# One change in three places of a mixer-and-experts kernel: who adds the directions, when the first z loads, how the stores are laid out

**Profiler page.** The page is one execution under the profiler, slowest core; times in us unless marked ns, Lnnn a source line. Parts: engine busy times, 40 slices in busy tenths (PEclk is TensorE's granted clock), DMA queues, the critical chain, the costliest instruction groups (busy, mean ns, idle before and its releaser), DMA issues. The chain is left out here.

```text
span 3853.3 us, 76319 instructions
## 1 busy us (share of the span) xinstructions
PE 3012.2 (78%) x21582; PEld 1974.6 (51%) x21582; DVE 3073.4 (80%) x6959; ACT 2608.0 (68%) x6555; POOL 2676.9 (69%) x2725
## 2 busy tenths in 40 slices
PE   6999976777777777777774677788888877788887
PEld 3667655666666666666662333344334333344333
DVE  4676755999999999999996477777777777777778
ACT  2556646888888888888884466666666666666666
POOL 1333433888888888888887766677677776777766
PEclk8999986555555555555555798999899889998999
DMA  3678675665565656565644121323231321323111
GB/s 155 183 223 239 189 204 151 168 164 165 162 169 162 166 162 166 162 167 163 166 140 172 50 107 58 116 73 117 68 121 64 106 78 61 111 72 121 62 40 38
DMA packets 710721, 506.99 MB, mean 132 GB/s; under 512 B 375317, under 2 KB 672373, under 8 KB 705142
## 3 DMA queue, kind: packets, MB, share of 16 engines
q1 hardware_dynamic: 710262, 501.60, 43.3%
HBM read 312.17 MB, written 188.77 MB: 130 GB/s over the span
## 5 line engine op out<-in xcount | busy, mean ns | idle before, releaser
L1480 ACT ACTIVATE part<-pair,gate 128x128 f32<-128x128 f32 x2304 | 655.0, 370 | 462.6 <-PE pair L1375 257.0
L930 POOL TENSOR_TENSOR rstd<-var,mhalf 96x8 f32<-96x8 f32 x384 | 838.9, 2185 | 146.4 <-DVE var L1096 146.3
L970 PE MATMUL pair<-t_w,shared 55*96 55x96 f32 x8192 | 764.8, 370 | 54.7 <-ACT sv L1020 44.7
L970 PEld LDWEIGHTS pair<-t_w,shared 55*96 55x96 f32 x8192 | 698.4, 254 | 125.6 <-ACT sv L1020 96.1
L1554 POOL TENSOR_TENSOR part<-part 128x256 f32<-128x256 f32 x576 | 417.9, 726 | 434.2 <-ACT part L1480 433.8
L1028 ACT ACTIVATE y_t<-y_t,rstd 96x128 f32<-96x128 f32 x1536 | 508.9, 406 | 229.3 <-POOL rstd L930 225.4
L1695 DVE SCALAR_TENSOR_TENSOR fin<-pair,gate,fin 128x128 f32<-128x128 f32 x1728 | 606.3, 351 | 62.1
L979 PE MATMUL bank<-ident,y_t 96*128 96x96 f32 x1536 | 348.1, 379 | 344.2 <-POOL y_t L939 325.9
L1375 PE MATMUL pair<-ew_hi,tok_hi 128*128 128x512 f16 x1152 | 473.0, 411 | 146.8 <-DVE fin L1695 104.6
L1084 DVE TENSOR_TENSOR y_t<-sv,y_t 96x768 f32<-96x768 f32 x512 | 503.9, 1003 | 68.1 <-ACT sv L1020 54.4
L1091 DVE BATCH_NORM_STATS2 stats<-y_t 96x6 f32<-96x256 f32 x1536 | 534.8, 407 | 0.0
(11 more groups left out here) (248 smaller groups left out, 5892.2 us busy)
## 6 DMA issues: line engine op xcount, KB each, us to landing
shared<-v_tokens SPq DMA_DIRECT2D x768, 96.0 KB
shared<-u_tokens SPq DMA_DIRECT2D x384, 192.0 KB, 2.6
v_tokens<-o_v SPq DMA_DIRECT2D x192, 192.0 KB, 2.5
u_tokens<-o_u SPq DMA_DIRECT2D x192, 192.0 KB, 2.8
z_cols<-zt SPq DMA_DIRECT2D x192, 192.0 KB, 2.8
z_rows<-zt SPq DMA_DIRECT2D x192, 192.0 KB, 2.7
zc<-z_cols SPq DMA_DIRECT2D x8, 4608.0 KB, 14.0
zr<-z_rows SPq DMA_DIRECT2D x64, 576.0 KB, 3.8
```

The source lines that it names most:

```text
L930: nc.gpsimd.tensor_tensor(rstd[0:LINE, n % 3, :, :], var[0:LINE, n % 3, :, :], mhalf[0:LINE, 0:1].unsqueeze(2).to_broadcast([LINE, CH, 2]) ...
L970: mm = nc.tensor.matmul(out[:, :, c, :], v_t[VR * r:VR * r + VK, k % 2, :, o * CB + c], t_w[VR * r:VR * r + VK, o * CB + c, :].rearrange(" ...
L1480: last = nc.scalar.activation(part[:, t % PR, e, :], pair[1][:, t % 2, e * C:(e + 1) * C], ACT.Copy, scale=gate[:, p, t, 4 + e:5 + e])
```

**Old kernel.**

| | before |
|---|---|
| median of three runs | 3855.19 us (3853.12 to 3861.73) |
| the profiled execution | 3855.14 us, span 3853.3 us |
| `project_in` | 0 to about 602 us |
| `mixer` | about 614 us to 2088 us |
| `experts` | from 2088.8 us (its first DMA issue) to the end |
| busy, share of the span | PE 78%, DVE 80%, ACT 68%, POOL 69% |
| DMA packets | 710721, of them 375317 under 512 B |

**Reference program.**

```python
x = x + conv_ref(ln_c(x))          # mixer
t = tokens(x); t = t + ffn_ref(ln_t(t))   # 8 experts, top 2 gated

def conv_ref(x):                   # four directions through one mixer
    seqs = [rows, columns, rows reversed, columns reversed]
    u, v = split(seqs @ W_in.T + b_in)
    u = silu(u)
    v = silu(depthwise_conv_7_taps(v) + dw_b)
    y = u * v
    y = layernorm_over_channels(y) * gamma + beta
    y = y @ W_out.T + b_out
    return 0.25 * (sum of the four directions, each turned back)
```

**Change tried.**

- **Directions.** POOL's `line_sum` is gone. POOL now runs `lines_out`, the scaling of the backward direction that DVE ran. PE's `turn` runs, for each of 4 lines, two plain f32 matmuls against the identity, one per direction, which add in PSUM, in place of one transpose of the sum.
- **First z.** `zc`, `zr` and their semaphores now live in the memory that u and v use in the mixer, and the first loads of both are issued in step 0 of the mixer's last half pass, after the convolution's last read of v and the last read of u. The experts block loads only x at its start.
- **Stores.** The u and v tokens of a chunk are permuted: partition p of the store holds tokens 3p, 3p+1, 3p+2 rather than p, 128+p, 256+p, so each partition writes 1536 B in a row rather than three pieces of 512 B. DVE writes `hf` in the matching permuted order.

```diff
@@ -89,10 +89,14 @@
         psum = [top.enter_context(nc.psum_tensor(f"bank{i}", [128, 512], F32)) for i in range(4)]
         pairs = [top.enter_context(nc.psum_tensor(f"pair{i}", [128, 2, 512], F32)) for i in range(2)]
 
+        shared = keep("shared", [128, N + 2 * HL * C // 2])
+        zc = shared[:, 0:N].rearrange("p (w h) -> p w h", w=W)
+        zr = shared[:, N:N + BN].rearrange("p (n t) -> p n t", n=KC)
+        s_zr = [top.enter_context(nc.semaphore(f"z_rows_loaded_{k}")) for k in range(ZG)]
+        s_zc = top.enter_context(nc.semaphore("z_cols_loaded"))
         inner = ExitStack()
         with inner:
             t_w = inner.enter_context(nc.sbuf_tensor("t_w", [128, C // 2, 2 * HL], F32))
-            shared = inner.enter_context(nc.sbuf_tensor("shared", [128, N + 2 * HL * C // 2], F32))
             v_t = shared[:, 0:VT_SIZE].rearrange("p (a l c) -> p a l c", a=2, l=LINE)
             u_s = shared[:, VT_SIZE:VT_SIZE + US_SIZE].rearrange("p (b l c) -> p b l c", b=US, l=CH)
             x_last = shared[:, 0:N]
@@ -184,6 +188,19 @@
     p0 = k % 2 * HL + n * CH
     src = src[:, p0:p0 + CH, :] if k < 2 else src[p0:p0 + CH, :, :].rearrange("h w c -> w h c")
     sp.dma_start(u_s[0:LINE, n % US, :, :], src).then_inc(s_us[n % US], 16)
+
+
+def load_zr(sp, g, b, k):
+    z_rows, zr, s_zr = g["z_rows"], g["zr"], g["s_zr"]
+    i, h = divmod(b, BPI)
+    a = h * BN + k * ZP * TB
+    sp.dma_start(zr[:, k * ZP:(k + 1) * ZP, :].rearrange("p n t -> p (n t)"), z_rows[i, :, a:a + ZP * TB]
+                 ).then_inc(s_zr[k], 16)
+
+
+def load_zc(sp, g, i):
+    z_cols, zc, s_zc = g["z_cols"], g["zc"], g["s_zc"]
+    sp.dma_start(zc[:, :, :].rearrange("p w h -> p (w h)"), z_cols[i, :, :]).then_inc(s_zc, 16)
 
 
 def project_in(nc, g):
@@ -308,10 +325,10 @@
                 def store(t):
                     i, n = divmod(t, NTB)
                     sp.wait_ge(s_v, t + 1)
-                    sp.dma_start(v_d[i, HALO + n * TB:HALO + (n + 1) * TB, :].rearrange("(j p) c -> p j c", j=TJ),
+                    sp.dma_start(v_d[i, HALO + n * TB:HALO + (n + 1) * TB, :].rearrange("(p j) c -> p j c", j=TJ),
                                  o_v[:, t % OR, :, :]).then_inc(s_out[t % OR], 16)
                     sp.wait_ge(s_u, t + 1)
-                    sp.dma_start(u_d[i, n * TB:(n + 1) * TB, :].rearrange("(j p) c -> p j c", j=TJ),
+                    sp.dma_start(u_d[i, n * TB:(n + 1) * TB, :].rearrange("(p j) c -> p j c", j=TJ),
                                  o_u[:, t % OR, :, :]).then_inc(s_out[t % OR], 16)
 
                 sp.dma_start(win_n[:, :, :], g["w_in"].rearrange("(s o) d -> o s d", s=2)).then_inc(s_w, 16)
@@ -771,7 +788,9 @@
                     dve.wait_ge(s_bc, t + 1)
                     if t >= NHF:
                         dve.wait_ge(s_hl, t - NHF + 1)
-                    nc.vector.tensor_tensor(hf[0:C - 1, t % NHF, :], x_chunk(t)[0:C - 1], pair[t % 2][0:C - 1, 0, 0:TB], ALU.mult
+                    nc.vector.tensor_tensor(hf[0:C - 1, t % NHF, :].rearrange("c (j p) -> c p j", j=TJ),
+                                            x_chunk(t)[0:C - 1].rearrange("c (p j) -> c p j", j=TJ),
+                                            pair[t % 2][0:C - 1, 0, 0:TB].rearrange("c (p j) -> c p j", j=TJ), ALU.mult
                                             ).then_inc(s_hf, 1)
 
                 def u_out(t):
...
@@ -917,6 +935,14 @@
                             load_next_u(*divmod(u, HCH))
                         if z >= 0:
                             store(*divmod(z, HCH))
+                        if hh == NH - 1 and s == 0:
+                            sp.wait_ge(s_conv, NH * NQH)
+                            sp.wait_ge(s_su, NH * HCH)
+                            for k in range(2):
+                                sp.wait_ge(s_zst[k], 16 * 4 * HCH // 2)
+                            load_zc(sp, g, 0)
+                            for k in range(ZG):
+                                load_zr(sp, g, 0, k)
                 for z in range(NH * HCH - 5, NH * HCH):
                     store(*divmod(z, HCH))
                 for k in range(2):
@@ -926,26 +952,27 @@
             def _(pool):
                 def power(at, n):
                     pool.wait_ge(s_mv, at(HCH, n + 1))
-                    after(pool, s_z, at(HCH, n - 2))
+                    after(pool, s_sf, at(HCH, n - 2))
+                    after(pool, s_sb, at(HCH, n - 2))
                     nc.gpsimd.tensor_tensor(rstd[0:LINE, n % 3, :, :], var[0:LINE, n % 3, :, :],
                                             mhalf[0:LINE, 0:1].unsqueeze(2).to_broadcast([LINE, CH, 2]), ALU.pow
                                             ).then_inc(s_r, 1)
 
-                def line_sum(at, k, n):
-                    pool.wait_ge(s_sf, at(HCH, n + 1))
-                    pool.wait_ge(s_sb, at(HCH, n + 1))
+                def lines_out(at, k, n):
+                    pool.wait_ge(s_r, at(HCH, n + 1))
                     p0 = k % 2 * HL + n * CH
-                    y = y_t[0:LINE, p0:p0 + CH, :, :]
-                    nc.gpsimd.tensor_tensor(y[:, :, :, 0], y[:, :, :, 0], y[:, :, :, 1], ALU.add).then_inc(s_z, 1)
+                    y = y_t[0:LINE, p0:p0 + CH, :, 1]
+                    factor = rstd[0:LINE, n % 3, :, 1:2].to_broadcast([LINE, CH, C])
+                    nc.gpsimd.tensor_tensor(y, y, factor, ALU.mult).then_inc(s_sb, 1)
 
                 def half_of(i, k, ahead):
                     at = At(i, k)
                     first = isinstance(i, int) and i == 0 and k == 0
                     for s in range(HCH):
                         if s >= LOUT:
-                            line_sum(at, k, s - LOUT)
+                            lines_out(at, k, s - LOUT)
                         elif not first:
-                            line_sum(at.then(-1), k - 1, s - LOUT + HCH)
+                            lines_out(at.then(-1), k - 1, s - LOUT + HCH)
                         power(at, s)
 
                 half_of(0, 0, 2)
@@ -956,7 +983,7 @@
                 half_of(B - 1, 2, 1)
                 half_of(B - 1, 3, 0)
                 for n in range(HCH - LOUT, HCH):
-                    line_sum(At(B - 1, 3), 3, n)
+                    lines_out(At(B - 1, 3), 3, n)
 
             @block.tensor
             def _(pe):
@@ -973,11 +1000,14 @@
                     mm.then_inc(s_conv, 1)
 
                 def turn(at, k, n):
-                    pe.wait_ge(s_z, at(HCH, n + 1))
                     after(pe, s_zt, at(HCH, n - 3))
+                    pe.wait_ge(s_sf, at(HCH, n + 1))
+                    pe.wait_ge(s_sb, at(HCH, n + 1))
                     for j in range(CH):
-                        mm = nc.tensor.transpose(bank[n % 4][:, j * LINE:(j + 1) * LINE],
-                                                 y_t[0:LINE, k % 2 * HL + n * CH + j, :, 0], ident[0:LINE, 0:LINE])
+                        for d in range(2):
+                            mm = nc.tensor.matmul(bank[n % 4][:, j * LINE:(j + 1) * LINE],
+                                                  y_t[0:LINE, k % 2 * HL + n * CH + j, :, d], ident[0:LINE, 0:LINE],
+                                                  start=(j == 0 and d == 0), stop=(d == 1), skip_group_check=True)
                     mm.then_inc(s_tr, 1)
 
                 def half_of(i, k, ahead):
@@ -1097,21 +1127,10 @@
                                             1.0 / (C * Z_SCALE ** 2), EPS_MIX / Z_SCALE ** 2, ALU.mult, ALU.add
                                             ).then_inc(s_mv, 1)
 
-                def lines_out(at, k, n):
-                    dve.wait_ge(s_r, at(HCH, n + 1))
-                    p0 = k % 2 * HL + n * CH
-                    y = y_t[0:LINE, p0:p0 + CH, :, 1]
-                    factor = rstd[0:LINE, n % 3, :, 1:2].to_broadcast([LINE, CH, C])
-                    nc.vector.tensor_tensor(y, y, factor, ALU.mult).then_inc(s_sb, 1)
-
                 def half_of(i, k, ahead):
                     at = At(i, k)
                     first = isinstance(i, int) and i == 0 and k == 0
                     for s in range(HCH):
-                        if s >= LOUT:
-                            lines_out(at, k, s - LOUT)
-                        elif not first:
-                            lines_out(at.then(-1), k - 1, s - LOUT + HCH)
                         line_stats(at, k, s)
                         for o in groups_of(s):
                             if ahead >= 1:
@@ -1126,8 +1145,6 @@
                 half_of(B - 1, 1, 2)
                 half_of(B - 1, 2, 1)
                 half_of(B - 1, 3, 0)
-                for n in range(HCH - LOUT, HCH):
-                    lines_out(At(B - 1, 3), 3, n)
 
 
 NH = 4 * B
...
@@ -1272,13 +1276,10 @@
 
                 def next_zr(b, k):
                     sp.wait_ge(s_zl, (b - 1) * KC + (k + 1) * ZP)
-                    load_zr(sp, b, k)
-
-                load_zc(sp, 0)
-                for k in range(ZG):
-                    load_zr(sp, 0, k)
```

(14 more changed lines are left out.)

**Estimate beforehand.** DVE was taken as the mixer's tightest engine, with PE's cost hanging on the clock. Mixer change 0, give or take 50 us, early z about 15 us and stores 10 to 15 us saved: 3828 us, 3765 to 3960 in 8 of 10 cases.

**Effect.** Run time went up by 17.2%.

The changed kernel takes 4517.34 us (median of four runs, 4512.71 to 4522.9), the kernel before 3856.78 us in the same rounds: ratio 1.1716, 95% interval 1.1698 to 1.1733. That is 660 us slower. The experts take about as long as before, the mixer does not.

The account below looks back on a forecast made before the run.

Parts of the forecast that it names:

- What bounded the mixer, and what would be next: Mixer steps with convolution, 4.0 us: DVE tightest, busy 15.48 of 16 us; relieved of scaling, ACT's 3.7 us would be next.
- I expect the full clock in most conv steps: Mixer: plain matmuls throughout leave PE no transpose breaks, so clock 1.00 and a convolution step of 3.8 to 4.0 us.
- the price of a record: PE's turn of 16 records: about 0.16 us each at half clock, 2.6 us; at full clock 1.3 to 1.4 us.
- The way to the other side: Mixer clock stays 0.50: step 5.6 instead of 4.0 us, up to 400 us lost; slower given 0.34.
- Early loading of z: Start of the experts: first z arrives 19.77 us late; loaded earlier, about 15 us go.
- Long stores: Late project_in, DMA 0.86 busy, PE only 65 of 100 us: pieces three times as long give 10 to 15 us.

**Why the prediction was wrong.**

The prediction, 3828 us within 3765 to 3960 us, held that the mixer would stay as long as it was. It became 678 us longer (2153 against 1475 us), and that is the whole result: the kernel took 4517.34 us against 3856.78 us.

- **The main cause.** PE's turn. Four transposes of a chunk, one record each, became eight plain f32 matmuls of two records each, 16 records, and such a record is dearer too: inside a turn the transposes started 160 ns apart, the plain records 213 ns. The turn (the transposing of one chunk of 4 lines) went from 0.85 to 3.66 us, a step with convolution from 4.0 to 6.55 us, and PE was 99% busy over 1200 us of the mixer while DVE fell to 50%. With POOL's scaling kept and the turn put back to one transpose a line (the backward direction left out) the kernel took 3729.2 us; with one plain matmul a line 4027.09 us; with two, as changed, 4517.34 us. With the whole first part undone it took 3849.7 us. So the work on PE alone makes 788 us between the first and the third, and the relief of DVE gives back 120 us of it.
- **What bounded the mixer, and what would be next: borne out.** The prediction named DVE as the tightest engine and ACT as the next one at 3.7 us a step. With the turn cheap and DVE relieved (one transpose a line) a step was 3.74 us, with ACT busy 1090 of 1200 us.
- **The step that failed first: "I expect the full clock in most conv steps".** The granted clock was 0.50 in the whole of 700 to 1900 us, with PE 99% busy. I had inferred the full clock from the convolution alone, which reached 1.00, and laid the half clock of the mixer to its transposes. With the transposes gone it stayed at half, even over 34 us of nothing but turns, PE busy 33.93 of 34 us; with one transpose a line it averaged 0.58. The Trainium skill ("TensorE: Matmul & The Clock Gate", Part 1: The HAM clock gate) ties the full clock to a PE that has been busy; that does not hold in these rows. Its Part 4 (PE-mode transpose) says that transposes do not count as busy the way matmuls do. The comparison here goes the other way: with the same operands, one transpose a line averaged 0.58 and one plain matmul a line 0.50. What holds the clock down in these turns was not settled. It is not a busy DMA: the first block of the kernel before stood at 1.00 for 400 us with a DMA share of 0.72, against 0.41 in the mixer after and 0.20 in the 34 us of turns.
- **The second step that failed: the price of a record, "a turn of 1.3 to 1.4 us" at the full clock and "about 2.6 us" at the half clock.** The prediction derived both from the convolution, whose matmuls run in pairs, two at a time on different rows of the array. It raised the price for a record that runs alone at the half clock, to 0.16 us, but for the full clock it used about the 77 ns of a paired record. Read alike, its own figures give 3.02 us over 16 pairs, 0.19 us a record, and 6 us over 39 pairs, 0.15 us a record: a turn of 3.0 or 2.5 us, and a step of about 5 us even at the full clock, above the 4.0 us of before. The trace showed 229 ns a record in the mixed steps (3.66 us over 16). No run shows a plain record of this shape at the full clock. Transposes there took 163 ns each over a turn and started 120 ns apart within it; 16 records at that price, an estimate, are 1.9 to 2.6 us, and with 2.5 us of convolution a step is 4.4 to 5.1 us. So the full clock would probably not have saved the change.
- **What the record's time is made of.** Halving the moving columns of half of the matmuls took off only 13 ns each, and the weight loads went on starting 213 ns apart. A load of 64 weight columns was 107 ns shorter than one of 128, which makes 128 columns 214 ns, an estimate, and in pure turns the loads were busy 33.69 of 34 us. So I read these turns as bound by the loading of y_t, with the streaming of 96 columns hidden behind it; no run cut the load without adding a cost, so it is not proven. The Trainium skill ("TensorE: Matmul & The Clock Gate", LDWEIGHTS (loading the stationary operand)) says that the load time goes by columns and not by rows; the durations agree as to the columns, and the rows were not varied. Its formula gives 107 ns for 128 columns, and these f32 loads took twice that.
- **The way to the other side** was named with the right cause, a clock that stays at 0.50, but priced at 5.6 us a step and "up to 400 us". The step measured 6.55 us, and the steps without convolution, which the price left out, were no longer spare time for PE: 12 turns of 3.66 us and 8 steps' convolution of 2.9 us make 67 us a half pass (one of 32 in the mixer, 12 chunks each), all of it PE's. The half pass had taken 44.8 us (from the turn at 1302.84 to the one at 1347.65 us in the trace of before). Over the 31 half passes with convolution that is about 690 us, near the 678 us measured.
- **Early loading of z: right in kind, smaller.** 15 us were forecast. Ahead of the experts' first work the idle time of 19.77 us went to 4.42 us. But in the kernel without the first part of the change the stores of z ran beside the early load, a store landed after 15.1 us instead of 1.8 us, ACT stood for 10.5 us, and the first work came only 4.7 us sooner. In the changed kernel the experts were 14 us shorter, but the same stall is in its mixer: ACT stood for 11.0 us, and PE, whose buffers ACT empties, stood for 4.6 us around the end of that.
- **Long stores: missed.** 10 to 15 us were forecast from storing u and v in pieces three times as long. The packets fell by 98 thousand and the DMA share from 0.86 to 0.75 late in the first block, but with these stores and the first part undone the block ended at the same time (the mixer's first work at 600.52 against 599.98 us). Three things stand against the gain: from 100 to 500 us PE was busy for 385 us in both kernels, so mainly the last 100 us of the block had room; there the engines' waits for stores fell only from 61.7 to 44.8 us; and the permuted order made the multiplication that writes `hf` 816 ns instead of 544 ns. Their shares were not tested one by one. Early z and long stores together measured 12 us (3849.7 against 3861.58 us, ratio 0.997), where the forecast had 25 to 30.

**What to carry to other kernels.**

Before work moves to an engine, count that engine's records at the price of the same shape and type in the same stretch: here a turn of four transposes (0.21 us each) was the nearest yardstick, and 16 records at that price already gave 3.4 us a turn. That it came so near was in part luck, since inside a turn a plain record takes 213 ns and a transpose 160 ns. If a price comes from records that run in pairs, undo the pairing at every clock at which it is used. An engine that is 96% busy beside the tightest one is a second limit; relief of the first is worth nothing if the second pays for it. Do not rest a sum on a clock that has yet to rise: work out the step at the clock that the stretch shows, and take a rise as a bonus.

**What the runs showed of the hardware.**

- A PE that is 99% busy can stay at half clock: 0.50 over 1200 us of convolution and plain f32 turns, and 0.50 over 34 us of turns alone, while convolution alone stood at 1.00. A DMA share of 0.72 stood beside the full clock for 400 us.
- At the half clock the records of small plain f32 matmuls (96 rows, 128 weight columns, 96 moving columns) started 213 ns apart, those of transposes of the same operands 160 ns; a plain matmul has two records, a transpose one. Half the moving columns took 13 ns off a matmul.
- A plain f32 load was 107 ns shorter with 64 weight columns than with 128 (182 against 289 ns, 225 against 332 ns).
- For a transpose of that shape the full clock took off a quarter, not half: 212 to 163 ns a record over one turn, 160 to 120 ns from start to start.
- Alternating between 128 and 64 weight columns cost more than the shorter load saved: 292 ns more for each of the 1536 halved matmuls (448 us), with idle time of 0.17 to 0.22 us before each pair of loads.
- With loads of 4.6 MB and four times 0.58 MB issued ahead, a store of 192 KB landed after 15.1 us instead of 1.8 us.
- On DVE a multiplication of 127 x 384 f32 whose result is written in permuted order took 816 ns, 544 ns in straight order.
